# A gated scan block whose TensorE and ScalarE programs are written out for all chunks instead of looping over turns of six

## The chip, the cores and the metric

The kernel runs on one core of one Trainium2 chip. The metric is the time of one execution on the device, in microseconds (us), as the median of the runs shown.

## What is computed

x has 4 batches, 1024 time steps and 512 channels. The block projects it, convolves it over time, normalizes it, runs a recurrence over the time steps with a state of 16 rows, gates the result and projects it back:

```python
xr, gate = jnp.split(x @ W_in.T, 2, axis=-1)          # 1024 inner channels each
xr = xr + t_emb[:, None, :]
xc = silu(causal depthwise conv of 4 taps (xr) + b_conv)
xn = (xc - mu) / jnp.sqrt(var + 1e-05) * ln_g + ln_b
Bm, Cm, dt = jnp.split(xn @ W_xproj.T, 3, axis=-1)
dt = jnp.tanh(dt @ W_dt.T + b_dt) * 0.01
Ad = 1.0 + dt * -jnp.tanh(A_log)
Bd = Bm * jnp.minimum(jnp.linalg.norm(xn, axis=-1, keepdims=True), 1.0)
# for each step: h = clip(h * ad + bd * xt, -10, 10);  yt = sum over the states of ct * h
out = x + ((y + D * xn) * silu(gate)) @ W_out.T
```

## The kernel before

The 1024 time steps are cut into 32 chunks of T = 32 steps; a chunk holds 4 batches x 32 steps = 128 tokens. The recurrence goes step by step: in each, VectorE multiplies the state by its decay and adds the new input (w, L1125), and clips it (g, L1130), for 128 partitions (4 batches x 2 halves of the channels x 16 states) x 512 channels. All other work is spread around these 32 steps of a chunk, for chunks ahead of the scan and behind it.

Each engine has a program of its own, a function `one(k, ...)` that issues its part of chunk k, and they meet by semaphores alone. The order within a chunk is written out by hand:

- TensorE (`one`, L596 to L664) goes through the steps t = 0 to 31 of chunk k. It brings the inputs of two steps at a time into PSUM (`bring_pair`, L416), contracts the states of four steps with C (`contract`, L425), and puts at fixed steps the transposes of chunk k's tokens (`to_tokens`, L476, t = 1), the product with W_xproj (`raw_stats`, L464, t = 2), the transposes of the next x (`x_transpose`, L406, t = 3), the transposes of y (`y_turn`, L440), the projections in (`in_quad`, L396: xr at the steps in XR0_AT and XR1_AT, the gate at those in GATE0_AT and GATE1_AT), the projection out (`out_part`, L455), and last `turn_u` (L508, t = 31).
- ScalarE (`one`, L897 to L953) empties PSUM. Chunk k begins with `rows_out(k - 1, 1)` (y_row, L693) and `tokens_out` (x_tok, L775), and ends with `u_rows` (u_turned, L827) and `gates(k, 1, ...)` (gate, L719).
- GpSimd adds and multiplies on SBUF (among others y_sum, L1161, and yg, L1170, in `turn_gate`), paced by VectorE's steps. SyncE issues all DMAs.

PSUM banks are handed over by counters: a_bank by a_full and a_free, b_bank by b_full and b_free. `x_transpose` waits for a_free, which ScalarE raises in `tokens_out` (L778) once it has copied a_bank; `to_tokens` waits for b_free, which ScalarE's last gate of the chunk before raises.

How each engine goes over the chunks differs. Every `one` is called for k from -3 to 32. VectorE's program is written out by a Python loop (L1134). TensorE and ScalarE use `chunks_by_six` (L210): chunks -3 to 2 are written out, then a hardware loop (`Fori`) of (32 - 4 - 3) // 6 = 4 turns of 6 chunks goes over chunks 3 to 26, and chunks 27 to 32 are written out again. SyncE and GpSimd use `chunks` (L198), with a hardware loop of 12 turns of 2 chunks over the same chunks 3 to 26. Six is what lets each buffer's number be fixed in the loop's body: two copies of most buffers, three of x_t.

Inside a loop k is not a number but an expression of the loop's counter. A wait such as

```python
pe.wait_ge(clipped, k * T + 4 * slot + 4)
```

is then a wait against a register whose value the engine computes beforehand, with register instructions of its own. In written-out chunks k is a Python integer, and the same line is a wait against a constant. The helpers `at`, `has`, `job_a` and `job_b` give the special cases of the first and last chunks, for integers alone.

Of the kernel before, what the change touches and what calls it, by code (L numbers as in the profile page):

```python
# [14 lines left out]
NCH = S // T  # L15
# [67 lines left out]
def build(nc, x, vec, w_in, w_out, w_bc, w_dtx, w_dt, nvec, sel, ident, perm, mask, out):  # L83
    with ExitStack() as ctx:
# [122 lines left out]
            for k in range(first + 2 * turns, NCH + 1):  # L207
                one(k, k % 2)

        def chunks_by_six(eng, one):  # L210

            first = 3
            for k in range(-3, first):
                one(k, k % 2, k % 3)
            turns = (NCH - 4 - first) // 6
            with eng.Fori(0, turns) as i:
                for n in range(first, first + 6):
                    one(i * 6 + n, n % 2, n % 3)
            for k in range(first + 6 * turns, NCH + 1):
                one(k, k % 2, k % 3)  # L220

        def at(k, which):
# [162 lines left out]
        def _(pe):  # L385
# [210 lines left out]
            def one(k, kp, k3):  # L596
# [12 lines left out]
                for t in range(T):  # L609
# [53 lines left out]
                    if t == 31 and front2a:  # L663
                        turn_u(k)  # L664

            chunks_by_six(pe, one)


        @block.scalar
        def _(act):  # L670
# [226 lines left out]
            def one(k, kp, k3):  # L897
# [54 lines left out]
                if front2b:  # L952
                    gates(k, 1, np_)  # L953

            chunks_by_six(act, one)


        @block.vector
# [316 lines left out]
```

## Time and profile before

| | |
|---|---|
| median of 3 runs | 1500.07 us |
| the runs | 1497.77, 1500.89, 1500.07 us |
| profiled execution, its own time | 1500.46 us |
| its span, first to last instruction | 1498.7 us |
| mean granted clock of TensorE | 0.974 |
| instructions | 31067 |

The profile is of one execution. A window of the trace (rows 3 below) gives a stretch's bounds in us from the start of the span, its length, then for each engine the busy us in it with the number of its instructions, the clock granted to TensorE as a share of full speed, the mean busy share of the DMA engines, and what they moved. TensorE appears as PE (matmuls) and PEld (loads of weights, which overlap matmuls); VectorE is DVE, ScalarE ACT, GpSimd POOL, SyncE SP. Register, branch, semaphore and DMA-issuing instructions aren't counted as busy. The start up to about 95 us fills the pipeline with the chunks -3 to -1, and after chunk 28 the projections for chunks ahead fall away.

### The profile page before, as it was taken

What the parts mean: (1) busy time and instruction counts of PE and PEld (TensorE: products, weight loads), DVE (VectorE), ACT (ScalarE), POOL (GpSimd) and SP (SyncE); (2) the same over time, 40 slices, a digit from 0 to 9 for tenths busy, and PEclk for the clock granted to TensorE, in tenths of its full rate; (3) what the DMA queues carried; (4) which work ended last, traced back from release to release, by engine and by line L of the source; (5) the groups of instructions that cost most, each with busy time, mean ns of one, the idle gap of its engine ahead of it and who ended that gap; (6) DMA issues with size and microseconds to landing.
All of it is one profiled execution on the core that took longest, in us unless ns stands there. A gap on an engine that the chain in (4) does not pass through costs nothing.

```text
span 1498.7 us, 31067 instructions
## 1 busy us (share of the span) xinstructions
PE 1414.0 (94%) x9696; PEld 862.0 (58%) x9696; DVE 1365.0 (91%) x2540; ACT 957.5 (64%) x2407; POOL 887.5 (59%) x777
## 2 busy tenths in 40 slices
PE   6589999999999999999999999999999999998884
PEld 6565656566665555656565565656556566554331
DVE  4599999999998999999899999989999999999993
ACT  4776676776666677666677766667776667775100
POOL 2146676667666666766666676666667666664212
PEclk8899999999999999999999999999999999999986
DMA  6333232333332233333323333322333333223300
GB/s 207 65 59 64 57 64 64 72 79 61 79 75 64 49 76 74 66 78 69 65 54 76 71 70 77 71 63 53 76 74 66 78 71 64 64 57 73 72 15 21
DMA packets 155799, 103.29 MB, mean 69 GB/s; under 512 B 74736, under 2 KB 142576, under 8 KB 155520
## 3 DMA queue, kind: packets, MB, share of 16 engines
q1 hardware_dynamic: 155648, 101.34, 31.1%
q8 instruction: 86, 1.41, 0.4%
q14 instruction: 65, 0.53, 0.1%
HBM read 23.71 MB, written 8.39 MB: 21 GB/s over the span
## 4 chain that ended last, share of the span: by engine, by line
PE 63%; DVE 29%; issue 5%; ACT 2%; POOL 1%; DMA 0%; ACTq 0%; POOLq 0%; SPq 0%; DVEq 0%
PE b_bank L400 17%; DVE w L1125 15%; PE y_ps L436 11%; PE o_ps L459 11%; DVE g L1130 11%; PE xb L421 9%; PE a_bank L400 6%; PE o_ps L473 3%; PE a_bank L505 1%; PE o_ps L452 1%; PE b_bank L484 1%; PE a_bank L413 1%; PE a_bank L484 1%; ACT taps L732 1%; PE o_ps L535 0%
## 5 line engine op out<-in xcount | busy, mean ns | idle before, releaser
L1125 DVE SCALAR_TENSOR_TENSOR w<-g,par,xb 128x512 f32<-128x512 f32 x1024 | 765.1, 747 | 42.0 <-PE xb L421 6.2
L1130 DVE TENSOR_SCALAR g<-w 128x512 f32<-128x512 f32 x1024 | 516.9, 505 | 25.8
L400 PEld LDWEIGHTS b_bank<-x_t,w_in_s 128*128 128x128 f32 x2944 | 349.3, 192 | 87.5 <-issue 85.7
L400 PE MATMUL b_bank<-x_t,w_in_s 128*128 128x128 f32 x2944 | 386.2, 281 | 1.1 <-ACT x_t L792 0.8
L436 PE MATMUL y_ps<-g,cw 128*32 128x512 f32 x2048 | 278.5, 616 | 6.0 <-DVE g L1130 5.7
L459 PE MATMUL o_ps<-w_out_s,yg 128*128 128x512 f32 x512 | 272.9, 628 | 3.4 <-POOL yg L1170 3.4
L732 ACT ACTIVATE taps<-b_bank,vec_s 128x128 f32<-128x128 f32 x960 | 254.8, 417 | 27.7 <-PE b_bank L400 25.4
L421 PE MATMUL xb<-xs,uw 64*128 64x512 bf16 x1024 | 225.7, 437 | 26.0 <-DVE w L1125 20.2
L252 POOL TENSOR_TENSOR cv<-taps 128x512 f32<-128x512 f32 x61 | 79.2, 1299 | 283.9 <-DVE w L1125 185.6
L421 PEld LDWEIGHTS xb<-xs,uw 64*128 64x128 bf16 x1024 | 73.4, 140 | 185.3 <-DVE w L1125 123.5
L257 POOL TENSOR_TENSOR cv<-cv,taps 128x512 f32<-128x512 f32 x122 | 149.4, 1225 | 17.3 <-POOL cv L252 7.6
L400 PEld LDWEIGHTS a_bank<-x_t,w_in_s 128*128 128x128 f32 x1024 | 126.6, 195 | 51.3 <-issue 50.3
L1161 POOL TENSOR_TENSOR y_sum<-y_sum,d_xn 128x512 f32<-128x512 f32 x64 | 87.7, 1371 | 93.5 <-ACT y_sum L702 81.4
L400 PE MATMUL a_bank<-x_t,w_in_s 128*128 128x128 f32 x1024 | 138.9, 285 | 2.6 <-ACT d_xn L752 2.6
L459 PEld LDWEIGHTS o_ps<-w_out_s,yg 128*128 128x128 f32 x512 | 81.1, 192 | 91.6 <-issue 87.8
L725 ACT ACTIVATE xc<-cv 128x512 f32<-128x512 f32 x61 | 68.9, 1130 | 73.5 <-POOLq L267 73.2
L1170 POOL TENSOR_TENSOR yg<-y_sum,gate 128x512 f32<-128x512 f32 x64 | 89.4, 1397 | 43.5 <-DVE w L1125 39.1
L276 POOL TENSOR_TENSOR x_tok<-x_tok,g_row 128x512 f32<-128x512 f32 x60 | 86.1, 1435 | 43.8 <-ACT x_tok L806 43.8
L806 ACT ACTIVATE x_tok<-x_tok,shift,rstd 128x512 f32<-128x512 f32 x64 | 48.6, 807 | 96.7 <-DVE shift L1005 96.7
L297 POOL TENSOR_TENSOR parts<-rem,parts 128x512 bf16<-128x512 f32 x60 | 74.0, 1255 | 22.5 <-DVE w L1125 13.1
L288 POOL TENSOR_TENSOR rem<-x_tok,parts 128x512 f32<-128x512 f32 x60 | 76.6, 1299 | 13.9 <-POOL cv L264 8.9
L280 POOL TENSOR_TENSOR x_tok<-x_tok,b_row 128x512 f32<-128x512 f32 x60 | 77.2, 1287 | 9.8 <-POOL x_tok L276 8.9
(112 smaller groups left out, 1486.2 us busy)
## 6 DMA issues: line engine op xcount, KB each, us to landing
xs<-parts SPq DMA_DIRECT2D x512, 128.0 KB
x_in<-x_d SPq DMA_DIRECT2D x32, 256.0 KB
uw<-u_turned SPq DMA_DIRECT2D x512, 4.0 KB
x_res<-x_d SPq DMA_DIRECT2D x32, 256.0 KB
out_d<-o_sb SPq DMA_DIRECT2D x32, 256.0 KB
w_in_s<-w_in_d SPq DMA_DIRECT2D x4, 512.0 KB, 8.2
w_in_s<-w_in_d SPq DMA_DIRECT2D x1, 2048.0 KB, 15.7
w_out_s<-w_out_d SPq DMA_DIRECT2D x1, 2048.0 KB, 19.7
```

Source lines behind the costliest of these rows:

```text
L252: eng.tensor_tensor(rows, tp[:, :, 0, :, 0:T], tp[:, :, 1, :, 1:1 + T], ALU.add).then_inc(step, 1)
L257: eng.tensor_tensor(rows, rows, tp[:, :, tap, :, tap:tap + T], ALU.add).then_inc(step, 1)
L276: eng.tensor_tensor(x_tok[kp][h][:, :], x_tok[kp][h][:, :], g_row[:, h, :], ALU.mult).then_inc(ln_step, 1)
L400: mm = pe.matmul(bank[:, TOK * s:TOK * s + TOK], w_in_s[:, c, col0 + chan(jh):col0 + chan(jh) + P], src[:, c, :], start=(c == 0), stop=(c ...
L421: mm = pe.matmul(xb[(2 * p + r) % XB][:, :], uw[kp][64 * r:64 * r + 64, :, p], xs[kp][64 * r:64 * r + 64, p, :], start=True, stop=True)
L436: mm = pe.matmul(y_ps[32 * c:32 * c + 32, :], cw[grp][:, 32 * s:32 * s + 32], g[:, t % RING, :], start=(r == 0), stop=(r == 3), tile_posit ...
L459: mm = pe.matmul(o_ps[:, :], yg[:, B * jh:B * jh + B, :], w_out_s[:, jh, :], start=(jh == 0), stop=(jh == NT - 1))
L732: last = act.activation(taps[quad][:, d, tap, :, HIST:HIST + T], bank[:, TOK * d:TOK * d + TOK].rearrange("p (b t) -> p b t", b=B), ACT.Co ...
L1125: dve.scalar_tensor_tensor(out=w[:, :], in0=g[:, (t - 1) % RING, :], scalar=par[kp][:, 0, t:t + 1], in1=xb[t % XB][:, :], op0=ALU.mult, op ...
L1130: dve.tensor_scalar(g[:, t % RING, :], w[:, :], LIM, -LIM, ALU.min, ALU.max).then_inc(clipped, 1)
L1161: pool.tensor_tensor(y_sum[:, :, :], y_sum[:, :, :], d_xn[kp][:, :, :].rearrange("p a (b t) -> p (a b) t", t=T)[:, :, sl], ALU.add).then_i ...
L1170: pool.tensor_tensor(yg[:, :, sl], y_sum[:, :, :], gate[kp][:, :, :].rearrange("p a (b t) -> p (a b) t", t=T)[:, :, sl], ALU.mult).then_in ...
```

## The change

TensorE and ScalarE go over the chunks by a new helper, `chunks_by_name`, which calls `one` with an integer for each k from -3 to 32. There is no loop on these two engines any more, and every wait is against a constant. What each chunk computes, in which order and into which buffers, stays. SyncE, GpSimd and VectorE stay as they are.

```diff
-        def chunks_by_six(eng, one):
-
-            first = 3
-            for k in range(-3, first):
-                one(k, k % 2, k % 3)
-            turns = (NCH - 4 - first) // 6
-            with eng.Fori(0, turns) as i:
-                for n in range(first, first + 6):
-                    one(i * 6 + n, n % 2, n % 3)
-            for k in range(first + 6 * turns, NCH + 1):
+        def chunks_by_name(eng, one):
+
+            for k in range(-3, NCH + 1):
                 one(k, k % 2, k % 3)
...
-            chunks_by_six(pe, one)
+            chunks_by_name(pe, one)
...
-            chunks_by_six(act, one)
+            chunks_by_name(act, one)
```

## Rows read from the trace of the kernel before

**Rows 1.** The page: busy us of each engine, share of the span, instructions.
```profile
PE 1414.0 (94%) x9696; PEld 862.0 (58%) x9696; DVE 1365.0 (91%) x2540; ACT 957.5 (64%) x2407; POOL 887.5 (59%) x777
```

**Rows 2.** Timeline of TensorE, two of its x_transposes: start us, us, engine, line, operation.
```profile
136.70 0.60 PE L413 MATMUL a_bank<-ident_s,x_in 128*128 128x128 f32 x4
179.72 0.60 PE L413 MATMUL a_bank<-ident_s,x_in 128*128 128x128 f32 x4
```

**Rows 3.** Windows: stretch, us; PE, PEld, DVE, ACT, POOL busy; clock, DMA share, GB/s.
```profile
136.70:179.72 43.02, 43.02 (x304) 26.27 (x304) 41.11 (x76) 29.94 (x76) 28.89 (x26) 1.00 0.32 64
179.72:222.94 43.22, 43.08 (x304) 26.27 (x304) 41.31 (x76) 29.98 (x76) 29.18 (x27) 1.00 0.34 70
352.20:395.29 43.09, 43.09 (x303) 26.27 (x303) 41.18 (x76) 30.06 (x76) 28.61 (x26) 1.00 0.34 70
438.38:529.43 91.05, 87.83 (x605) 52.99 (x604) 82.95 (x152) 60.03 (x152) 57.28 (x51) 0.98 0.30 66
701.80:791.72 89.92, 86.41 (x604) 52.62 (x604) 82.52 (x151) 59.80 (x152) 56.95 (x51) 1.00 0.33 68
964.09:1053.94 89.85, 86.40 (x605) 52.63 (x605) 82.53 (x151) 59.78 (x152) 56.98 (x51) 1.00 0.32 68
1226.30:1269.33 43.03, 43.03 (x304) 26.28 (x304) 41.12 (x76) 30.09 (x76) 28.53 (x26) 1.00 0.33 70
1269.33:1312.35 43.02, 43.02 (x304) 26.27 (x304) 41.08 (x77) 29.95 (x76) 29.32 (x26) 1.00 0.33 70
...
1312.35:1498.68 186.33, 150.69 (x854) 70.51 (x853) 154.25 (x269) 57.90 (x136) 67.21 (x58) 0.89 0.22 47
...
179.72:1226.30 1046.58, 1036.25 (x7226) 631.13 (x7226) 989.50 (x1800) 721.18 (x1824) 684.90 (x601) 1.00 0.32 69
```

**Rows 4.** Chain of waits in order of time: start us, us, what.
```profile
477.63 5.31 issue
...
1003.34 5.52 issue
```

**Rows 5.** Timeline of ScalarE at the second and third branch taken.
```profile
746.83 0.60 ACT L693 ACTIVATE y_row<-y_ps 128x512 f32<-128x512 f32 x1 [5.31 <-issue]
...
1009.05 0.60 ACT L693 ACTIVATE y_row<-y_ps 128x512 f32<-128x512 f32 x1 [5.23 <-issue]
```

**Rows 6.** Timeline of TensorE at the first branch taken.
```profile
478.66 0.45 PE L421 MATMUL xb<-xs,uw 64*128 64x512 bf16 x2 [1.78 <-issue]
...
484.88 1.11 PE L413 MATMUL a_bank<-ident_s,x_in 128*128 128x128 f32 x4 [1.44 <-ACTq L778]
```

**Rows 7.** Timeline of ScalarE at the end of the loop, the branch not taken.
```profile
1266.22 0.60 ACT L693 ACTIVATE y_row<-y_ps 128x512 f32<-128x512 f32 x1 [0.20 <-PE y_ps L436]
```

**Rows 8.** Windows: columns as in rows 3, behind the first branch taken.
```profile
484.60:488.00 3.40, 3.12 (x14) 1.06 (x14) 1.91 (x6) 3.29 (x8) 0.00 (x0) 0.50 0.59 120
```

**Rows 9.** DMA queues: whole span, 475 to 480 us, 550 to 600 us: packets, MB, share.
```profile
q8 instruction: 86, 1.41, 0.4%
...
q8 instruction: 2, 0.03, 2.6%
...
q8 instruction: 3, 0.05, 0.4%
```

**Rows 10.** Timelines of VectorE and GpSimd at a clip at 140, 183, 356 us.
```profile
140.51 1.24 DVE L1130 TENSOR_SCALAR g<-w 128x512 f32<-128x512 f32 x1
...
183.61 1.16 DVE L1130 TENSOR_SCALAR g<-w 128x512 f32<-128x512 f32 x1
...
183.21 1.27 POOL L1161 TENSOR_TENSOR y_sum<-y_sum,d_xn 128x512 f32<-128x512 f32 x1 [2.46 <-ACT y_sum L702]
...
356.47 0.85 DVE L1130 TENSOR_SCALAR g<-w 128x512 f32<-128x512 f32 x1
...
355.77 1.27 POOL L1161 TENSOR_TENSOR y_sum<-y_sum,d_xn 128x512 f32<-128x512 f32 x1 [2.17 <-ACT y_sum L702]
...
174.21 0.43 DVE L1130 TENSOR_SCALAR g<-w 128x512 f32<-128x512 f32 x1
```

## Prediction

> **What bounds the kernel now.** I read the page first: TensorE is busy for 94% of the span, VectorE for 91%, and the others for under two thirds [rows 1]. An average doesn't say which of the first two sets the pace, so I went on to one chunk. The kernel repeats the same work for every chunk, and TensorE's input transposes (L413) come once in each; the distance between two of them is the period of a chunk [rows 2]. The windows that begin and end at such transposes are the second view [rows 3]. In the chunk from 136.70 to 179.72 TensorE is busy for all of its 43.02 us, at a granted clock of 1.00, and VectorE for 41.11. So TensorE sets the pace there. A busy matmul array isn't at its peak for that, but there is no hole in which its next instruction could have started for want of a partner.
>
> In the same view the reader is to see three kinds of period:
> - Written-out code. 136.70 to 179.72 (chunk 1 to 2) takes 43.02, and so does 1269.33 to 1312.35 (27 to 28). In both, TensorE's and ScalarE's programs are already what the change makes of all chunks.
> - Inside a turn of the loop: 352.20 to 395.29 takes 43.09. Of the 24 periods between chunks 2 and 26, 17 are of this kind: all 24 take 1046.58, the seven others, given here and in part 3, take 43.22 + 91.05 + 89.92 + 89.85 = 314.04, and 732.54 / 17 = 43.09.
> - Around the end of a turn: two periods together take 91.05, 89.92 and 89.85 instead of 86.0. In the first, TensorE's busy time is 3.2 us short of the stretch; in the others 3.5.
>
> The loop runs chunks 3 to 26 in 4 turns of 6, so the branch back is taken three times, after chunks 8, 14 and 20. The chain of waits has an "issue" piece at each of these three places, 5.31 us in the first and 5.52 in the last [rows 4]: time in which an engine waited for nothing that the profile shows. The timelines tell whose. At the second place ScalarE starts the first eviction of a turn (y_row, L693) at 746.83, after 5.31 us of "issue"; at the third it is 5.23 [rows 5]. TensorE has its own hole of 1.78 us at 478.66, and at 484.88 a second wait of 1.44 us for ScalarE's queue (L778), since the transposes need a_bank, which ScalarE gives back late [rows 6]. The counter-example is the end of the loop, after chunk 26: the same two ScalarE instructions, and the branch isn't taken. There y_row starts after 0.20 us, a plain wait on TensorE [rows 7], and the period across it is 43.03 [rows 3].
>
> **The change part by part.** Durations are of the profiled execution: span 1498.7 us, its own time 1500.46, which is 0.39 above the median of 1500.07.
>
> 1. *The branch back, taken 3 times on both engines.* It goes. Two ordinary periods inside a turn are 2 x 43.09 = 86.18, so the three ends of a turn cost 91.05 - 86.18 = 4.87, 89.92 - 86.18 = 3.74 and 89.85 - 86.18 = 3.67 us: 12.3 in all. The holes of ScalarE (over 5 us each) aren't the price; of the 5.31, 5.31 - 3.74 = 1.6 lies beside work that TensorE had ahead. The first costs 1.2 more than the others because the granted clock stood at 0.50 from 484.6 to 488.0 [rows 8], its 1.2 GHz level, right after TensorE's waits; no dip follows the other two holes. I take it that a dip which follows a hole goes with the hole.
>
> 2. *Instructions on registers.* In the loop each wait against a semaphore goes against a register that has to be computed on the same engine; written out, it is a constant. The price is the difference of the ordinary periods: 43.09 - 43.02 = 0.07 us a chunk. Over all 24 chunks that is 24 x 0.07 = 1.7. It shows at one place only, the start of a chunk, where TensorE's transposes of to_tokens wait for ScalarE's gate.
>
> 3. *The entry into the loop.* The period from 179.72 to 222.94 is 43.22, 0.13 over the ordinary one of the loop: 0.1 us, which goes too.
>
> The sum can be made in one step, free of how I split it: the 24 periods from 179.72 to 1226.30 take 1046.58 us [rows 3]; 24 x 43.02 = 1032.48; the difference is **14.1 us**.
>
> 4. *What takes the place of the registers.* Waits on constants that don't fit into an instruction become semaphore instructions of their own. These are in the written-out chunks as well, so the 43.02 holds them: nothing more.
>
> 5. *Fetching the program.* A straight program is read once from end to end. TensorE's and the others' programs come by instruction queues; q8 has 86 packets over the whole run now, and in the 5 us around a taken branch q8 fetches 2 [rows 9]. Because one turn of the loop is six chunks, the program is evidently streamed in during a turn too (3 packets of q8 in 50 ordinary microseconds). So the traffic stays about the same, less what the branches fetch. I cost it at 0. What hides it is that the fetch runs beside execution; without that cover each late fetch would cost as the branch does (below).
>
> 6. *Other engines.* SyncE's and GpSimd's programs keep their loops of two chunks, VectorE's was written out already. None of their instructions moves. Who is late next at the start of a chunk? ScalarE's gate, then TensorE's transposes, at the written-out pace of 43.02, with TensorE still busy without a hole.
>
> What a page of the Trainium skill says bears on part 1. "Runtime: NRT & Kernel Launch", section "Instruction fetch mechanics", says that a taken branch whose target lies outside the window of two pages makes the engine fetch the target page before it goes on. The trace agrees as far as it goes: the two packets of q8 and the holes stand where the branch is taken [rows 5, 9], and none where it isn't [rows 7]. The same skill in "Advanced Engine Details and Errata", section "Control Flow Timing", puts a compare-and-branch at about 108 ns; three of them on two engines would by that be worth 0.65 us as an estimate, against the 12.3 that the rows show.
>
> Forecast: span 1498.7 - 14.1 = 1484.6; against the median, 1500.07 - 14.1 = **1486.0 us**.
>
> **The rivals.**
>
> *The hole isn't the branch's (no change).* Every sixth chunk something else could be due, such as a piece of program that isn't there in time, which the written-out program needs as well; then only parts 2 and 3 are gained, 1.8 us: 1498.3. For it: the profile names no cause but "issue". Against it: the same code point with the branch not taken has no hole [rows 7], and all three that are taken have one. The skill's 108 ns for a branch would be on this rival's side, had the rows shown no hole. 3%.
>
> *VectorE becomes the pace (smaller gain).* In written-out chunks the clip of step 7 (L1130) takes 1.16 us instead of 0.85, as it ends only after GpSimd's y_sum (L1161) does: 184.77 against 184.48, and in the loop 357.32 against 357.04 [rows 10]. If VectorE rather than TensorE set the pace, 0.31 x 24 = 7.4 us of the gain would be lost: 1493.4. Against it: the period from 136.70 to 179.72 holds a long clip too, 1.24 us at 140.51, and still takes 43.02 with TensorE busy throughout. It decides only once VectorE's other steps have no slack, and they have about 0.7 us, 1.16 less a clip that nothing holds up, 0.43 [rows 10]. What no row shows is SyncE and GpSimd in their loops while the other two are written out. 3%.
>
> *The straight program isn't there in time (slower).* ScalarE and TensorE then stop where a new piece of program is due (16 KB on q8, 1.41 MB over 86 [rows 9]) as they now stop at branches, at 3.7 us a time (the cheapest end of a turn). It decides from 14.1 / 3.7 = 4 such stops in 24 chunks. One in every chunk would give 24 x 3.7 - 14.1 = 75 us more: 1575. For it: in five sixths of a turn nothing differs from now, but TensorE's straight program has never been seen for more than three chunks on end after the start. Against it: inside a turn, also code that isn't held and has to be fetched, all 17 periods are 43.09 without a hole. 3%.
>
> **How the numbers follow.** My forecast has 91%, the rivals 9. The three runs shown lie 3.1 us apart, from 2.3 below the median to 0.8 above; where clock dips fall in the last 186 us (mean clock 0.89 there [rows 3]) can move as the phases shift, by about 1.2 each. So the range is the forecast's own: down to 1482.5 for the low end of the scatter (2.3) and a dip less (1.2), up to 1490.0 for its upper end (0.8) and two or three dips more, or one stop for a piece of program (3.7). 0.2%, 3 us, is about what a measurement of this kernel tells from no change. Faster by more: the forecast and the VectorE rival, 94%. Within: the first rival, 3%. Slower: the last, 3%.
>
> **What would show it.** Distances of 43.02 between the L413 transposes of all chunks 1 to 28; no "issue" before y_row L693 over 1 us; ScalarE without waits at the former ends of a turn; fewer than 86 packets on q8; clock 1.00 from 136 us to the end of chunk 28. I am wrong if holes of some us stand at other places, or if periods come out at 43.09 or above with VectorE busy where TensorE isn't.

## The result, and the profile after

The changed kernel takes 1488.30 us (median of 4 runs, 1486.31 to 1489.45) against 1500.48 (4 runs, 1497.77 to 1501.92): a ratio of 0.992 with a 95% interval of 0.9901 to 0.9939, 12.2 us less (by the interval, 9 to 15). The forecast was 1486.0, 14.1 less. The profiled execution has a span of 1487.4 us, its own time is 1489.27. On the page, the lines that answer to [rows 1] and to the queues of [rows 9], and the two highest shares of the chain of waits:

```profile
PE 1415.6 (95%) x9696; PEld 865.3 (58%) x9696; DVE 1361.4 (92%) x2540; ACT 953.9 (64%) x2407; POOL 885.9 (60%) x777
...
q8 instruction: 77, 1.26, 0.4%
q14 instruction: 56, 0.46, 0.1%
...
DVE 82%; issue 9%; PE 6%; ACT 1%; POOL 1%; DMA 0%; POOLq 0%; SPq 0%; DVEq 0%; ACTq 0%
```

TensorE is busy as long as before within about 0.1%, on as many matmuls. The whole program is 29737 instructions instead of 31067; q8 fetches 77 packets instead of 86. The windows of the changed kernel, columns as in [rows 3]: the first two periods, chunks 2 to 26 together, the two periods around the former first end of a turn, the period of chunk 27 to 28, what lies behind, and its last part, beside that of the kernel before in a fence of its own:

```profile
0.00:137.12 137.12, 101.11 (x718) 84.16 (x718) 96.98 (x247) 88.46 (x219) 47.20 (x46) 0.84 0.39 98
...
137.12:180.14 43.02, 43.02 (x304) 26.28 (x303) 41.11 (x76) 29.91 (x76) 28.82 (x25) 1.00 0.32 65
180.14:223.29 43.15, 43.09 (x304) 26.28 (x304) 41.24 (x76) 29.96 (x76) 29.11 (x26) 1.00 0.32 69
180.14:1212.74 1032.60, 1032.54 (x7226) 630.67 (x7226) 986.85 (x1800) 717.87 (x1824) 684.61 (x601) 1.00 0.33 70
438.39:524.42 86.03, 86.03 (x604) 52.54 (x604) 82.22 (x151) 59.81 (x152) 57.05 (x51) 1.00 0.32 70
1255.76:1298.78 43.02, 43.02 (x303) 26.28 (x303) 41.08 (x77) 29.91 (x76) 29.33 (x26) 1.00 0.33 69
1298.78:1487.37 188.59, 152.90 (x854) 71.68 (x853) 154.23 (x269) 57.85 (x136) 67.28 (x58) 0.88 0.21 47
1460.78:1487.37 26.59, 13.25 (x28) 5.00 (x28) 0.82 (x2) 1.79 (x3) 3.78 (x3) 0.63 0.04 10
```

```profile
1474.35:1498.68 24.33, 11.61 (x28) 4.46 (x28) 0.29 (x1) 1.79 (x3) 3.78 (x3) 0.71 0.05 11
```

The reader sees where the time went. The same 7226 matmuls between chunks 2 and 26 take 1032.60 us instead of 1046.58: 13.98 less. The two periods that took 91.05 take 86.03, with TensorE busy in all of them and the clock at 1.00. But the end came out 188.59 instead of 186.33, and the start 137.12 instead of 136.70. From 162.00 us behind the 28th x_transpose on, both kernels have the same 28 matmul instructions left; there the mean clock is 0.63 instead of 0.71, and the stretch is 26.59 instead of 24.33. These 28 themselves start later too, 162.90 instead of 162.34 us behind that transpose; from the first of them to the end it is 25.69 instead of 23.99. So 1.70 of the 2.26 us lie over the last matmuls, and 0.56 before. That gives the span: 13.98 - 2.26 - 0.42 = 11.3, from 1498.7 to 1487.4.

ScalarE's timeline at the place of the first branch, which answers to [rows 5] (y_row is L686 now, the gate L712), and TensorE's, which answers to [rows 6]:

```profile
477.36 0.60 ACT L712 ACTIVATE gate<-b_bank 128x512 f32<-128x512 f32 x1 [0.17 <-ACT u_turned L820]
478.30 0.60 ACT L686 ACTIVATE y_row<-y_ps 128x512 f32<-128x512 f32 x1 [0.35 <-PE y_ps L429]
...
476.81 0.43 PE L414 MATMUL xb<-xs,uw 64*128 64x512 bf16 x2
...
481.41 0.60 PE L406 MATMUL a_bank<-ident_s,x_in 128*128 128x128 f32 x4
```

There is no "issue" in front of y_row any more, TensorE goes on at once, and its x_transpose finds a_bank free.

One line of the page must be read with care: the chain of waits runs over VectorE for 82% where it ran over TensorE for 63% before. Nothing has passed from one to the other: in the windows TensorE is busy for 1032.54 of 1032.60 us. As I read it, the two engines go in step, and the shares of the chain depend on which of them it follows back at each meeting.

### The profile page after: what moved, and what is told of

It reads as the page before. It is cut to its first block, busy times and chain, and to the rows that moved or that the text cites. A ratio compares the mean times of both kernels' runs of the same rounds, so it can differ in the third digit from the quotient of the medians.

```text
span 1487.4 us, 29737 instructions
## 1 busy us (share of the span) xinstructions
PE 1415.6 (95%) x9696; PEld 865.3 (58%) x9696; DVE 1361.4 (92%) x2540; ACT 953.9 (64%) x2407; POOL 885.9 (60%) x777
## 4 chain that ended last, share of the span: by engine, by line
DVE 82%; issue 9%; PE 6%; ACT 1%; POOL 1%; DMA 0%; POOLq 0%; SPq 0%; DVEq 0%; ACTq 0%
DVE w L1118 45%; DVE g L1123 33%; PE b_bank L393 1%; DVE u L1018 1%; PE o_ps L452 1%; PE xb L414 1%; ACT taps L725 1%; PE o_ps L466 1%; DVE var L988 1%; PE o_ps L528 0%; PE y_ps L429 0%; DVE bcd_part L1004 0%; DVE var L992 0%; DVE u_parts L1024 0%; DMA vec_s<-vec_d 0%
```

## The experiments

Ten runs follow, nine of them of further kernels and one of the changed kernel again. "The stretch" is always from the 2nd to the 26th chunk's x_transpose (1046.58 before, 1032.60 changed), "the end" what lies behind the 28th's (186.33 and 188.59).

**One engine looped, the other written out.** The changed kernel with `chunks_by_six` for one of the two engines:

```diff
-            chunks_by_name(pe, one)
+            chunks_by_six(pe, one)
```

> The written-out kernel with TensorE alone back in its loop of 4 turns of 6. My theory: each engine stands still at its own taken branch, and ScalarE's stop of over 5 us is the one that sets the price. Without it TensorE's own hole (1.78 us in the kernel before) is all that is left: each of the three ends of a turn costs 1.8 to 2.2 us, the stretch from the 2nd to the 26th chunk's x_transpose takes 1032.6 + 3 x 2 = 1038.6 us, or up to 1040 if TensorE's registers bring the 0.07 a chunk. Rival (the stops add up, half each): also about 2 here. Rival (the hole isn't the branch's): no hole, 1032.6.

```diff
-            chunks_by_name(act, one)
+            chunks_by_six(act, one)
```

> The written-out kernel with ScalarE alone back in its loop. My theory: ScalarE's stop is the longer one and hides TensorE's, so all of the price comes back: 3.7 us for each of three ends of a turn, 1032.6 + 11 = 1043.7, and up to 1045.5 with registers. Rival (the stops add up, half each): 1.9 a turn, 1038.3. Rival (not the branch): 1032.6 with no hole.

They took 1493.49 and 1502.22 us, one run each, beside 1500.87 for the kernel before. The windows of the kernel with TensorE looped (the stretch, and the two periods around the first end of a turn), and of the one with ScalarE looped (the stretch, and the three ends of a turn):

```profile
180.21:1218.45 1038.24, 1032.77 (x7226) 630.43 (x7226) 988.74 (x1800) 718.45 (x1824) 683.77 (x601) 1.00 0.33 70
...
438.53:526.76 88.23, 86.11 (x605) 52.54 (x604) 82.80 (x152) 59.87 (x152) 57.20 (x51) 1.00 0.33 69
```

```profile
178.55:1227.69 1049.14, 1038.92 (x7227) 632.80 (x7227) 989.47 (x1800) 720.42 (x1824) 683.89 (x601) 0.99 0.32 69
...
436.79:527.63 90.84, 87.77 (x605) 52.94 (x604) 83.06 (x152) 59.92 (x152) 57.30 (x51) 0.98 0.29 66
699.71:790.94 91.23, 87.70 (x604) 52.95 (x604) 83.05 (x152) 59.91 (x152) 57.30 (x51) 0.98 0.32 66
963.02:1055.61 92.59, 89.04 (x605) 54.10 (x605) 83.07 (x152) 59.92 (x152) 57.02 (x51) 0.96 0.31 65
```

TensorE's loop alone costs 5.64 us on the stretch, 1.9 a turn, as my theory had it. ScalarE's alone costs 16.54: all of what both cost before (13.98), and 2.6 more. The expected 11 to 12.9 was too low because of the clock. In the kernel before it fell behind one hole of three; here the mean of all three pairs is below 1.00, and the third is the longest, at 0.96. The rival by which the stops add up, half each, is out: ScalarE's stop is the long one and covers TensorE's. The timeline of ScalarE's third place shows the same hole as in the loop of both:

```profile
1008.08 0.60 ACT L698 ACTIVATE y_row<-y_ps 128x512 f32<-128x512 f32 x1 [5.34 <-issue]
```

Queue q8 fetched 86 packets with TensorE looped and 77 with ScalarE looped, q14 56 and 66. So q8 carries TensorE's program, and ScalarE's comes by q14. (q14 isn't ScalarE's alone: it has 70 packets in the kernel below that writes out SyncE and GpSimd.) All ordinary periods are 43.02 in both kernels, within 0.01, though one engine of each runs on registers. The period of chunk 2 to 3 is 43.22 with TensorE looped, as in the kernel before, and 43.14 with ScalarE looped.

**Registers without a taken branch.** One turn of 24 chunks:

```diff
-            turns = (NCH - 4 - first) // 6
+            turns = 1
...
-                for n in range(first, first + 6):
-                    one(i * 6 + n, n % 2, n % 3)
+                for n in range(first, first + 24):
+                    one(i * 24 + n, n % 2, n % 3)
```

> The kernel before with one turn of 24 chunks on TensorE and ScalarE: registers and a loop as before, but no branch is taken. My theory: no hole anywhere, periods of 43.09 in the loop (0.07 for the registers), stretch 1032.6 + 1.7 = 1034.3 us. Rival (the registers cost more than the periods show, the branch less): a stretch nearer 1046. Rival (something is due every sixth chunk): three holes as before.

This one tells nothing of registers: by its count of instructions, 29743, six more than the changed kernel, a loop of one turn is built with constants. It is the changed kernel again: 1488.77 us in one run, the stretch 1032.60, the end 188.51. The next took its place.

**One taken branch.** The same edit with 2 turns of 12.

> The kernel before with 2 turns of 12 chunks on TensorE and ScalarE: registers in all looped chunks, one branch taken, after chunk 14. My theory: one hole of ScalarE of 5.0 to 5.3 us, the two periods around it 89.9 us (91 to 92.6 if clock dips follow), ordinary periods 43.09 when both engines run on registers, 43.02 outside: the stretch from the 2nd to the 26th chunk takes 1032.6 + 22 x 0.07 + 3.8 = 1038 us. Rival (a longer body has more to fetch, so a longer hole): over 8 us of hole, the two periods over 93. Rival (the hole comes every sixth chunk): three holes.

1495.18 us in one run; 31051 instructions, so the registers are there. An ordinary period, the two around the branch, the stretch, and ScalarE's first eviction behind the branch:

```profile
352.00:395.09 43.09, 43.09 (x303) 26.28 (x303) 41.18 (x76) 30.02 (x76) 28.58 (x26) 1.00 0.33 70
696.71:787.97 91.26, 87.89 (x605) 53.02 (x604) 82.92 (x152) 59.86 (x152) 57.31 (x51) 0.98 0.31 66
179.52:1218.87 1039.35, 1035.81 (x7227) 631.26 (x7227) 989.12 (x1800) 720.76 (x1824) 684.49 (x601) 1.00 0.33 69
```

```profile
741.59 0.60 ACT L693 ACTIVATE y_row<-y_ps 128x512 f32<-128x512 f32 x1 [5.16 <-issue]
```

One hole of 5.16 us, though the body is twice as long; one pair of 91.26, with a clock dip; and 43.09 as the ordinary period. The stretch is 1.35 over the 1038 expected, which left the dip out. The hole goes with the branch taken, not with every sixth chunk nor with the length of this body. The 0.07 us a chunk is there when both engines run on registers, and with neither alone.

**SyncE and GpSimd written out too.**

> The written-out kernel with SyncE's and GpSimd's loops written out as well. TensorE sets the pace, so periods stay at 43.02. The period from chunk 2 to 3, still 43.15 in the changed kernel, falls to 43.02 if it comes from the entry of those loops, and stays at 43.15 if it comes from the data's own start. VectorE's clip of step 7 is long (1.1 us or more) in all chunks and costs nothing; by the rival in which VectorE sets the pace the periods rise by up to 0.3, the stretch to 1039.

1488.52 us in one run. The period of chunk 2 to 3, the rest of the stretch, and one of VectorE's clips of step 7, now over 1 us in 22 of the 24 chunks:

```profile
179.63:222.77 43.14, 43.08 (x303) 26.26 (x303) 41.23 (x76) 29.98 (x76) 29.09 (x26) 1.00 0.34 70
222.77:1212.23 989.46, 989.46 (x6925) 604.16 (x6925) 945.61 (x1726) 688.73 (x1748) 666.49 (x576) 1.00 0.33 70
```

```profile
398.76 1.14 DVE L1116 TENSOR_SCALAR g<-w 128x512 f32<-128x512 f32 x1
```

The long clip of 1.14 us is there, and TensorE is busy for 989.46 of 989.46: it costs nothing, as VectorE has slack. In the changed kernel the same clip stays short in an ordinary chunk:

```profile
356.69 0.78 DVE L1123 TENSOR_SCALAR g<-w 128x512 f32<-128x512 f32 x1
```

So what makes the clip long isn't TensorE's and ScalarE's written-out code, but that of SyncE and GpSimd. And the 0.12 us that the period of chunk 2 to 3 has over 43.02 isn't a loop's entry, since no loop is left.

**What a taken branch waits for.** Six small loops on ScalarE behind the end, 3 turns each (the body's other instructions write columns of x_t that nobody reads):

```diff
+            def spin(n, done):
+                with act.Fori(0, 3) as i:
+                    act.wait_ge(spun, i + done)
+                    act.activation(lead[:, 0:1], eps[:, :], ACT.Copy)
+                    for j in range(n - 1):
+                        last = act.activation(body[:, j:j + 1], eps[:, :], ACT.Copy)
+                    last.then_inc(spun, 1)
+            for which, n in enumerate((60, 120, 180, 240, 360, 480)):
+                spin(n, 3 * which + 1)
```

> The written-out kernel; behind its last instruction ScalarE runs six loops of 3 turns with bodies of 60, 120, 180, 240, 360 and 480 tiny activations, each turn led by one that can be told apart, so the whole time is longer by these and says nothing. If a taken branch costs by what has to be fetched, the wait before the leading activation is short (under 1 us) for bodies that the engine still holds, about two fetched pieces of 8 KB (up to 240 instructions), and near 5 us for the longer ones. Rival (a taken branch costs 5 us on ScalarE at any length, as on TensorE 3.4): about 5 us in all six.

ScalarE's timeline, the second and third turn with 240 and with 360 instructions, and the second with 480:

```profile
1602.26 0.20 ACT L958 ACTIVATE lead<-eps 128x1 f32<-128x1 f32 x1
...
1624.80 0.20 ACT L958 ACTIVATE lead<-eps 128x1 f32<-128x1 f32 x1
...
1682.76 0.20 ACT L958 ACTIVATE lead<-eps 128x1 f32<-128x1 f32 x1 [1.71 <-issue]
...
1717.92 0.20 ACT L958 ACTIVATE lead<-eps 128x1 f32<-128x1 f32 x1 [1.45 <-issue]
...
1798.16 0.20 ACT L958 ACTIVATE lead<-eps 128x1 f32<-128x1 f32 x1 [1.59 <-issue]
```

Up to 240 instructions the taken branch costs nothing that is seen; from 360 on it costs 1.45 to 1.71 us. So the length decides, as the theory had it, and the rival of 5 us at any length is out. But the size was wrong: 1.6, not 5. What differs from the kernel is the DMA traffic, which was about nil here. So the same loops ran beside copies:

```diff
+            for batch in range(26):
+                if batch > 0:
+                    sp.wait_ge(spin_moved, batch * 16 * DMA)
+                for h in range(2):
+                    for j in range(JROWS):
+                        ...
+                        sp.dma_start(rows, parts[h][:, 0, :]).then_inc(spin_moved, DMA)
```

> The kernel with the six small loops behind its end again, and beside them SyncE now repeats the copies of parts to xs (16 copies of 128 KB at a time, as a chunk of the kernel issues them). Without that traffic the wait at a taken branch was 0 for bodies up to 240 instructions and 1.45 to 1.71 us for 360 and 480. Theory (the fetch of the branch's target queues behind the copies): 0 up to 240 as before, and 4 to 5.5 us at 360 and 480 while copies run. Rival (the 5 us inside the kernel have another cause, such as the restart of ScalarE's own waits): still 1.5 to 1.7.

ScalarE's timeline, 360 and then 480 instructions:

```profile
1646.25 0.20 ACT L967 ACTIVATE lead<-eps 128x1 f32<-128x1 f32 x1
...
1686.84 0.20 ACT L967 ACTIVATE lead<-eps 128x1 f32<-128x1 f32 x1 [6.88 <-issue]
1686.95 2.52 ACT L969 ACTIVATE x_t<-eps 128x1 f32<-128x1 f32 x26
1693.84 31.19 ACT L969 ACTIVATE x_t<-eps 128x1 f32<-128x1 f32 x333 [4.38 <-issue]
...
1821.68 0.20 ACT L967 ACTIVATE lead<-eps 128x1 f32<-128x1 f32 x1 [6.38 <-issue]
```

With copies at about 90 GB/s the same branch costs 6.38 to 6.88 us instead of 1.6, more than the 4 to 5.5 expected, and 26 instructions later (46 in one turn of the longest body) the engine stops a second time, for 4.38. The bodies of up to 240 still show no wait.

The trace holds the fetch itself. With idle DMA engines q14's packet of 8 KB starts 0.1 us before the body's last activation has ended and takes 0.57 us, and the next turn begins 1.3 us after it has landed (at 1682.76). Beside the copies the packet starts 4.7 us after the body's end and takes 0.61, and the next turn begins 1.6 us after it (at 1686.84). So the packet is no slower; it starts later. In the kernel before, ScalarE's second hole, from 741.5 to 746.8 us, has one such packet too: it starts 3.0 us into the hole, takes 0.67, and y_row follows 1.7 us after it. The DMA queues from 741 to 747 us:

```profile
DMA packets 648, 0.65 MB, mean 109 GB/s; under 512 B 32, under 2 KB 646, under 8 KB 646
...
q14 instruction: 1, 0.01, 0.7%
```

So the 5 us are a fetch of program at the taken branch. That the copies of xs delay it is shown for the small loops, and carried over to the kernel by its traffic; the GB/s alone don't give the size, as the wait is 5.2 to 5.3 us here at 109 and 6.4 to 6.9 there at 90.

**The end and the start.** The changed kernel was timed again, and beside it one with filler matmuls (into b_bank, free since chunk 30, read by nobody) for the end:

```diff
+            def warm(n, cols):
+                pe.wait_ge(b_free, job_b(NCH - 2, B_GATE1) + 1)
+                for _ in range(n):
+                    pe.matmul(b_bank[:, 0:cols], ident_s[:, :], g_row[:, 0, 0:cols], start=True, stop=True)
...
+                    if at(k, NCH - 1) and t >= 19 and t % 2 == 1:
+                        warm(1, 256)
...
+                    if t == 0 and at(k, NCH):
+                        warm(2, 512)
                     if t == 0 and back:
                         contract(k - 1, SLOTS - 1)
+                    if t == 0 and at(k, NCH):
+                        warm(1, 512)
...
                         y_turn(k - 1, 1)
+                    if t == 4 and at(k, NCH):
+                        warm(4, 512)
```

> The changed kernel again, timed against the one before on the same chip. If the 2 us that its gain fell short of 14.1 are clock dips at the start and end that fall otherwise from run to run, the difference of the medians comes out between 11 and 15 us, the stretch from the 2nd to the 26th chunk again at 1032.6, and the end behind the 28th chunk's x_transpose between 186 and 189. If the short end belongs to the program itself, the end is 188.6 again within 0.2.

> The written-out kernel with filler matmuls on TensorE into a free bank: 7 of 128x256 in chunk 31 from step 19 on, and 2, 1 and 4 of 128x512 in the waits behind the last step. Their output is read by nobody. My theory: the clock stays at 1.00 to the end instead of 0.50 for the last 24 to 28 us, the last contraction takes 1.07 instead of 1.94 us, y's transposes 0.6 instead of 1.1, the last projection out 7 instead of 10: 4 us less at the end, 1484.5 against 1488.3. Rival (the fillers are in the way of the last steps, the clock doesn't come back): same or up to 3 us slower.

On one chip: before 1498.93 (9 runs, 1496.90 to 1502.78), changed 1487.63 (5 runs, 1486.49 to 1488.81, ratio 0.9924, 0.991 to 0.9937), with fillers 1484.78 (4 runs, 1483.44 to 1486.19, ratio 0.9901, 0.9886 to 0.9917). The changed kernel's stretch is 1032.60 again and its end 188.43, which both readings allow. What tells them apart is that ends come in two groups: five profiles have 188.4 to 188.6, among them both of the changed kernel; the kernel before and the two with one engine looped have 186.3 to 187.0, one profile each. That speaks for the second reading, that the long end comes with the program. But it isn't the writing out either, since the kernel with a loop of two turns has 188.48. The start does scatter: the 2nd x_transpose comes at 180.14 us in the first profile of the changed kernel and at 178.48 in the second, beside 179.72 in the kernel before, so the 0.42 above says nothing. Last matmuls of the changed kernel timed again, of the one with fillers, and the last projection of the kernel before:

```profile
1460.01 1.94 PE L429 MATMUL y_ps<-g,cw 128*32 128x512 f32 x8 [3.22 <-DVE g L1123]
1462.66 1.12 PE L445 MATMUL o_ps<-perm_s,y_row 128*128 128x128 f32 x4 [0.72 <-ACT y_row L686]
1467.14 10.15 PE L452 MATMUL o_ps<-w_out_s,yg 128*128 128x512 f32 x16 [3.36 <-POOL yg L1163]
```

```profile
1462.73 1.06 PE L429 MATMUL y_ps<-g,cw 128*32 128x512 f32 x8
...
1464.69 0.60 PE L445 MATMUL o_ps<-perm_s,y_row 128*128 128x128 f32 x4
1465.13 3.60 PE L593 MATMUL b_bank<-g_row,ident_s 128*128 128x512 f32 x8
1468.66 7.13 PE L452 MATMUL o_ps<-w_out_s,yg 128*128 128x512 f32 x16
```

```profile
1481.83 8.56 PE L459 MATMUL o_ps<-w_out_s,yg 128*128 128x512 f32 x16 [3.36 <-POOL yg L1170]
```

The same projection takes 10.15 us without fillers, the first part at 1.2 GHz, and 7.13 with them; it took 8.56 in the profile of the kernel before. That is 1.6 of the 2.1 us between the two ends: how long the clock stays down behind TensorE's last waits. The rest lies earlier, and there too the clock is lower: 0.94 in the first 119.49 us behind the 28th x_transpose of the changed kernel, 0.97 in the kernel before. With fillers the end is 184.78. The last kernel adds 10 fillers of 128x512 (into y_ps, also free there) in TensorE's two waits of 7 us at the start:

```diff
                 select(-1, 0)
+                warm_start(4)
                 turn_u(-2)
+                warm_start(6)
```

> The kernel with filler matmuls at the end, and 10 more fillers (128x512, into y_ps) in TensorE's two waits of 7 us at 46 and 53 us, read by nobody. If the clock then stands at 1.00 from about 55 us on, raw_stats takes 2.0 instead of 3.5 us, the projection into b_bank 3.8 instead of 6.2, that into a_bank 3.8 instead of 5.4, and the second chunk's x_transpose comes 2 to 5 us earlier than 179: 1481 against 1484.8. Rival (the start is set by VectorE, ScalarE and GpSimd, not by TensorE): no gain, 1484 to 1486, although the clock is up. Worse: the fillers run past the end of the waits at 1.2 GHz, up to 3 us later.

1479.24 us (4 runs, 1478.38 to 1480.03) against 1501.09 for the kernel before (7 runs, 1497.09 to 1504.02): ratio 0.9858, 0.9837 to 0.9879. Start to 2nd x_transpose, 46 to 87 us, and the end, first of the changed kernel timed again, then of this one:

```profile
0.00:178.48 178.48, 140.48 (x1018) 107.26 (x1019) 138.96 (x322) 118.21 (x295) 77.59 (x70) 0.90 0.38 90
46.00:87.00 41.00, 21.98 (x149) 20.88 (x150) 29.38 (x72) 30.30 (x74) 14.54 (x11) 0.75 0.30 56
1297.12:1485.55 188.43, 152.83 (x854) 71.56 (x853) 154.31 (x269) 57.84 (x136) 67.32 (x58) 0.88 0.22 47
```

```profile
0.00:174.77 174.77, 148.21 (x1038) 108.97 (x1039) 138.84 (x322) 117.93 (x295) 77.56 (x70) 0.93 0.39 92
46.00:87.00 41.00, 31.74 (x190) 24.34 (x189) 30.33 (x70) 29.95 (x72) 14.51 (x11) 0.88 0.34 64
1293.42:1476.39 182.97, 157.16 (x882) 75.04 (x881) 153.28 (x269) 57.92 (x136) 67.44 (x58) 0.92 0.23 48
```

TensorE's clock sets part of the start too: 3.7 us there and 5.5 at the end, 9.2 of the span, and 1479.24 where 1481 was expected. The 3.7 are more than the scatter: the 2nd x_transpose of all other profiles comes between 178.5 and 180.7 us, here at 174.77. The end is 1.8 shorter than with the same fillers at the end alone: there a contraction before the last waits still takes 1.94 us, here 1.07. So not all of the 5.5 is the doing of the end's own fillers.

## Why the prediction held, and where it missed

The time fell in the range, on the side forecast, 2.3 us above the number given, of which 0.4 is that the kernel before has a median of 1500.48 with the fourth run. The other 1.9 aren't clear of noise by the medians (9 to 15 us less, 14.1 forecast); the profiles show where they lie. Step by step:

- *What bounds the kernel.* Right: TensorE is busy for 1032.54 of 1032.60 us, and the period is 43.02 everywhere but at chunk 3.
- *Part 1, the branches* (12.3 us). Right. The former ends of a turn take two plain periods, and no dip of the clock is left in the stretch. The experiments add what the trace of before couldn't: ScalarE's stop alone makes the whole price, TensorE's alone 1.9 of it. That a dip goes with its hole was right, but how many holes are followed by one isn't fixed: one of three with both looped, three of three with ScalarE looped, none of three with TensorE looped.
- *Part 2, the registers* (1.7). The size was right, 0.07 a chunk in loops on both engines. The reason was too simple. Neither engine's registers cost anything alone in an ordinary period; both together do, at the place where TensorE's to_tokens waits for ScalarE's gate. Which instruction is late there stays open.
- *Part 3, the entry* (0.1). This step failed. The period of chunk 2 to 3 is 43.15 in the changed kernel, and 43.14 without any loop on any engine. Of the 0.20 that it had over 43.02, 0.07 went. That part is TensorE's loop: it is there with TensorE looped alone (43.22), not with ScalarE looped alone (43.14). The 0.13 that stayed isn't a loop's, and its cause is open. It is what the sum of 14.1 has over the 13.98 measured.
- *Parts 4 to 6.* Right: nothing was paid for the semaphore instructions, the fetching, or the engines left as they were.
- *The sum against the whole time.* The missed term is the end, which I let stand at its old length and gave only the range: it is 2.1 to 2.3 us longer. Most of it is the clock, 1.2 GHz for longer over the same last matmuls. The range's upper side, made for two or three such dips, took this in. The start's 0.42 is scatter. Why the low clock lasts longer isn't settled; the kernel with two turns of 12 has it too.
- *The rivals.* The hole that isn't the branch's is refuted by the loop of two turns. VectorE didn't become the pace. The rival's premise failed too: the clip stayed short in the changed kernel (0.78 us), and where it is long, with SyncE and GpSimd written out (1.14), nothing is lost. The program that isn't there in time didn't come true, but its mechanism is real: with quick instructions and copies beside it, ScalarE stops in the middle of a body for 2.8 to 4.7 us. ScalarE's instructions in this kernel take 0.2 to 1.3 us each, where those of the small loops start every 0.09; that this gives the fetch its time is likely, but no run varied it.
- *The rule on taken branches.* By the Trainium skill, "Runtime: NRT & Kernel Launch", section "Instruction fetch mechanics", a taken branch waits for a fetch only if its target lies outside a window of two pages. The small loops agree that the length decides: with idle DMA engines q14 fetches nothing in the second and third turn of 240 instructions, and turns of 360 wait. The same section of the Trainium skill gives blocks of 16 KiB, 256 instructions. Here the packets on q14 are of 8 KB (0.46 MB over 56), and in the body of 480 one comes every 11.95 us, which at 0.093 us an instruction is 128 instructions; the measurement decides. How many such pieces ScalarE holds stays open; what is measured is that 240 instructions are held and 360 aren't. The Trainium skill, "Advanced Engine Details and Errata", section "Control Flow Timing", puts a compare-and-branch at about 108 ns. That can fit only the branches whose target is held: there the next turn's first activation starts 0.03 us after the last one has ended, against 1.5 to 6.9 us otherwise.

## What to carry to other kernels

A loop whose body is longer than what the engine holds pays at every turn, and the more the busier the DMA engines are at that moment: look for "issue" in front of the body's first instruction, and read the price from the periods, since an engine's hole is not what the kernel loses. If the first and last chunks are written out already, they show what writing out all of them will give, to a tenth of a us here. And take the sum to the whole time only after asking what the end does when it comes at another moment. Where TensorE has waits, at the start and the end, a kernel with filler matmuls had a span 9.2 us shorter, beside the 12.2 of this change.

## What the hardware showed that I had not expected

- The wait behind a taken branch out of what is held takes 1.45 to 1.71 us on ScalarE with idle DMA engines and 6.38 to 6.88 with 90 GB/s of copies. The fetched packet takes 0.6 us in both; it starts later. And the next piece of program can be late again, 26 instructions on, by 4.38 us.
- With 24 matmuls that compute nothing (10 at the start, 14 at the end) the span is 9.2 us shorter, 1476.4 against 1485.6 in the two profiles.
- The chain of waits can show 82% on VectorE while TensorE is busy for 1032.54 of 1032.60 us.
